# The mixing product of a beat of windowed attention placed between the turns and the layer products

### What does this kernel compute?

```python
q, k, v = heads(x @ Wq + bq), heads(x @ Wk + bk), heads(x @ Wv + bv)   # 8 heads, 32 and 16 wide
scores = stack([einsum('bhsd,bhsd->bhs', q, kp[:, :, w:w + S]) for w in range(65)], -1) * scale
p = softmax(where(valid, scores + rel_bias, NEG), axis=-1)
out = sum(p[..., w, None] * vp[:, :, w:w + S, :] for w in range(65))   # the mixing
res = out @ Wo + bo
xs = layer_norm(x + res, ln1_g, ln1_b)
xs = layer_norm(xs + relu(xs @ W_lin + b_lin), ln2_g, ln2_b)
```

### Which lines change?

The call of the mixing product moves from the end of TensorE's beat to the place between the turns and the layer products. No product, wait or buffer is added or taken away, and the other engines' programs are the same.

```diff
                     turn(t)
+                    if t:
+                        mix(t - 1)
                     layers(t)
                     for x in due(t)[1:]:
                         product(x)
-                    if t:
-                        mix(t - 1)
```

### What does the profiler show before the change?

One profiled execution on the slowest core, in us unless ns is written; L12 is line 12 of the kernel. 1 busy time (PEld: TensorE's weight loads), 2 busy tenths in 40 slices (PEclk: granted clock), 3 DMA queues, 4 the chain that ended last, 5 costly groups with the idle time before them and its releaser, 6 DMA issues. The chain is left out here.

```text
span 1401.7 us, 41322 instructions
## 1 busy us (share of the span) xinstructions
PE 1163.2 (83%) x13526; PEld 781.7 (56%) x13527; DVE 975.7 (70%) x2315; ACT 759.9 (54%) x1980; POOL 709.8 (51%) x758
## 2 busy tenths in 40 slices
PE   3983398999989898799978888887788989799944
PEld 1552144444444443465655555566587978699943
DVE  4996889888898964567777776777656665344425
ACT  1221545454555533578867667665566656477730
POOL 3000287777877884012166645555156767555530
PEclk9997599999999999999999999999899999899975
DMA  3000100000000001321111112113112222222228
GB/s 132 0 0 17 32 1 1 0 0 0 0 0 0 0 1 52 112 47 30 42 50 42 53 32 69 46 47 98 53 52 67 74 76 80 76 66 67 67 70 318
DMA packets 69646, 69.04 MB, mean 49 GB/s; under 512 B 13791, under 2 KB 58719, under 8 KB 69111
## 3 DMA queue, kind: packets, MB, share of 16 engines
q1 hardware_dynamic: 58487, 44.70, 12.0%
q0 software_dynamic: 8704, 18.11, 3.9%
q10 hardware_dynamic: 2304, 4.20, 0.8%
HBM read 31.49 MB, written 24.61 MB: 40 GB/s over the span
## 5 line engine op out<-in xcount | busy, mean ns | idle before, releaser
L2056 ACT ACTIVATE XA<-a_ps,e_b 128x128 f32<-128x128 f32 x576 | 165.0, 369 | 114.2 <-PE a_ps L1690 108.5
L1898 ACT ACTIVATE a_E<-a_E,a_nm 128x96 f32<-128x96 f32 x512 | 148.8, 363 | 89.0 <-DVE a_nm L2175 88.8
L1468 POOL DMA_INDIRECT picks<-XA x144 | 140.7, 977 | 95.7 <-ACT XA L2050 72.4
L477 POOL TENSOR_TENSOR s_pc<-s_wide,VP 128x512 f32<-128x512 f32 x112 | 143.1, 1278 | 61.3 <-ACT s_wide L556 55.3
L1700 PE MATMUL a_pt<-e_shared,XA 128*128 x1152 | 161.8, 284 | 12.9 <-ACT XA L2056 9.4
L710 PE MATMUL s_pbc<-s_AT,s_sel 120*128 120x512 bf16 x400 | 134.5, 386 | 31.5 <-ACT s_wide L556 16.8
L1690 PE MATMUL a_ps<-XA 128*128 128x128 f32 x1152 | 158.3, 281 | 2.8 <-DVE XA L2417 2.7
L468 POOL TENSOR_TENSOR s_acc<-s_acc,s_pb 128x512 f32<-128x512 f32 x112 | 142.3, 1271 | 22.0 <-DVE s_pb L639 21.5
L1700 PEld LDWEIGHTS a_pt<-e_shared,XA 128*128 128x128 f32 x1152 | 143.0, 195 | 17.6 <-issue 15.5
L721 PE MATMUL s_pout<-s_pa,s_opT 128*128 128x512 f32 x288 | 151.6, 608 | 0.0
L1690 PEld LDWEIGHTS a_ps<-XA 128*128 128x128 f32 x1152 | 143.6, 196 | 8.3 <-issue 7.3
(11 more groups left out here) (298 smaller groups left out, 2410.5 us busy)
## 6 DMA issues: line engine op xcount, KB each, us to landing
a_V<-a_VT SPq DMA_DIRECT2D x176, 68.0 KB, 2.5
XA<-slots SPq DMA_DIRECT2D x144, 66.0 KB
c_y<-picks SPq DMA_DIRECT2D x16, 512.0 KB
X<-in_x SPq DMA_DIRECT2D x8, 512.0 KB, 8.3
out<-c_o ACTq DMA_DIRECT2D x16, 256.0 KB
picks<-XA POOLq DMA_INDIRECT x144
slots<-in_c_pad SPq DMA_DIRECT2D x32, 66.0 KB
e_w<-in_w SPq DMA_DIRECT2D x1, 2048.0 KB, 7.8
```

Of the source, the lines that this page charges most:

```text
L477: nc.gpsimd.tensor_tensor(prod_c[k][:].rearrange("p (a b) -> p a b", a=HALF), wide[k][:].rearrange("p (a b) -> p a b", a=HALF), window(n, ...
L1468: nc.gpsimd.indirect_dma_start(out=picks[ph], out_offset=bass.IndirectOffsetOnAxis(ap=block_rows[j][:, P:P + 1].bitcast(U32), axis=0), in_ ...
L1898: act.activation(E[t % 2][:, o, :], E[t % 2][:, o, :], ACT.Exp, bias=nm[:, t % 2, o:o + 1]).then_inc(powered, 1)
L2056: ins = act.activation(hT[j % 2][:, q * P:(q + 1) * P], p_h[j % 2][:, q * P:(q + 1) * P], ACT.Gelu, bias=ew.b1[:, bass.ds(e, 1), q:q + 1]. ...
```

### How long did it take before?

| | us |
|---|---|
| median of 3 runs (lowest, highest) | 1407.22 (1403.95, 1417.57) |
| the profiled execution's own time, its span | 1403.52, 1401.7 |
| busy over the span: TensorE products, weight loads | 1163.2, 781.7 |
| busy over the span: VectorE, ScalarE, GpSimd | 975.7, 759.9, 709.8 |
| from 810 to 860 us: TensorE products, VectorE, ScalarE | 39.93, 34.63, 32.20 of 50.00 |
| from 860 to 910 us: TensorE products, VectorE, ScalarE | 43.18, 37.73, 32.69 of 50.00 |

### Faster or slower?

Run time went up by 0.93%.

| | before | after |
|---|---|---|
| median of 20 runs, us (lowest, highest) | 1405.47 (1397.76, 1417.57) | 1418.47 (1408.41, 1428.44) |
| profiled execution, us; its span | 1403.52; 1401.7 | 1413.72; 1411.9 |
| attention: first scores to last turned mixed rows, us | 561.0 to 1006.0 | 560.0 to 1018.1 |

The kernel became slower: the ratio of after to before is 1.0093, with a 95% interval of 1.0071 to 1.0114. In the two profiled executions the attention lasts 445.0 and 458.1 us, 13.1 us more, while the spans differ by 10.2 us: the loss arises there.

A forecast was written before the change was run, and what follows sets the result against it. The prediction took attention to be bound by a ring of TensorE with VectorE and ScalarE through the shared banks. Its terms, 5.2 - 2.2 - 1.5 = +1.5 us, gave 1409 us, no change, range 1397 to 1421 us.

The forecast's parts named there:

- the sum behind it: Attention beats: 5.2 us of cost less gains of 2.2 and 1.5 us, giving +1.5 us.
- the waits for VectorE give up some of their time: Before the layer products: 0.74 us of mixing fits into 11 beats' waits, but most returns as longer waits for emptying.
- seven second-centring beats at 0.74 us: Centring beats without a wait ahead: product, copy and scores each come 0.74 us later, costing 5.2 us.
- credited only 1.5 us: First-variance beats waiting for VectorE: a gain of 0.25 us in each of 6, about 1.5 us.
- The gain at the linear product: Where the linear product waits for GpSimd, 3 beats: up to 0.74 us gained each, 2.2 us.
- Putting nothing down for the later projections: Products behind the layer products come later, and VectorE's work with them; no cost was counted.
- The rival that was named: Later layer products expose bank emptying in some 39 beats: 29 us more, 1436 us; slower by over 1% had chance 0.19.

### Why the time came out inside the range, and why the reasons given were mostly wrong

The forecast was 1409 us, no change, between 1397 and 1421; 1418.47 was measured, 0.93% slower than before. The range held by its width, with 2.5 us left to its upper end, and not by the sum behind it: +1.5 us stands against +13 us.

The main cause is the order of two other engines' programs. It has two parts that the runs separate. (Each beat carries one of four layer products in turn: first variance, linear, second centring, second variance. The late projection is the one that TensorE makes behind them.)

First, TensorE's layer products in the beat of the second variance start a run of ScalarE almost without gaps, some 4.8 us long, that ends with a copy of mixed rows and with the square on which the first variance of the next beat waits. The mixing used to fill TensorE's time behind these products; put ahead of them it delays them by its 0.74 us, and ScalarE waits: 7.9 us for these products after the change, 0.9 before. With the mixing ahead in these beats alone (and the division early in them) the kernel took 1412.53 us, 1.0035 times the time before (1.0018 to 1.0053); ScalarE's wait was 9.8 us, and TensorE's wait for the square rose from 3.7 to 8.8 us. In the change itself the end of that run is waited for by the next mixing, through the copy: 4.8 us in place of 0.6.

Second, the late projection now ends the beat, and VectorE takes it before it divides the mixed rows; TensorE's turning of these rows then waited 10.2 us in place of 2.1. With the division put ahead of the take, the change cost 0.57% in place of 0.93%, and that wait was 0.9 us; the intervals of the two ratios overlap. Where the mixing stood behind the layer products but ahead of the projection, the same order of VectorE's made 1.0114 out of 1.0036, and there the intervals are apart (1.0080 to 1.0148, 1.0012 to 1.0061).

Step by step:

- That the waits for VectorE give up some of their time and that longer waits for the emptied shared banks take it back was right: 33.2 to 23.2 us on one side, 10.5 to 24.7 us on the other.
- The price put on this, seven second-centring beats at 0.74 us, +5.2 us, was near as a wait (3.1 to 8.7 us for ScalarE's copy that empties the bank, though over 11 beats) and wrong as a loss: with the mixing ahead in the first-variance and second-centring beats alone, and the division early in them, the kernel took 0.9999 times the time before (0.9974 to 1.0025). The waits for VectorE were 12.3 us shorter there, and the square's 3.7 us were gone; the prediction had credited only 1.5 us.
- The gain at the linear product, 2.2 us, did not come to the time. Its wait for GpSimd fell from 3.6 to 0.2 us, but adding these beats to those of the second variance left the ratio at 1.0045 against 1.0035.
- Putting nothing down for the later projections, and VectorE's work with them, was a step that failed. VectorE takes them in order ahead of the division: 0.36% between 1.0093 and 1.0057, and 0.78% where the mixing stood behind the layer products.
- The beat of the second variance had no term at all. In the waits before, ScalarE's run showed only as the wait of the first variance for its square, 3.7 us over 6 beats. That term alone is 0.35%.
- The rival that was named, emptying exposed in three beats of four at 29 us, did not come: the emptying rose by 14.2 us, and the waits for VectorE fell by 10.0.

Something stays open. The two parts, 0.35% and 0.36%, do not make up the whole 0.93%, and TensorE's waits do not add up to the time. In the attention of the profiled executions TensorE idled 69.4 us before and 77.5 after the change, but only 63.3 to 70.9 us in the six kernels tried; what is longer there is its busy time, 385 to 395 us in place of 376.6 for the same products, at mean granted clocks of 0.92 to 0.94 in place of 0.95, that is with more of it at the lower level of 1.2 GHz. Over all executions a lower clock is not the price of the mixing ahead in the beats of the second variance: the median granted clock was 0.932 there and 0.930 in the runs of the kernel before beside it. It may be a part of the 1.0114, where it was 0.924 to 0.929 against a median of 0.930. With both the layer products' old place and the early division, the kernel still took 1.0036 times the time before, with 387.7 us of busy time at 0.93. No run separates the clock from the order.

### What carries over to other kernels?

When work moves within one engine's order, list every engine that reads what the moved work stood behind, and follow its program to the next thing that the first engine waits for. Here ScalarE's wait for the delayed products, 0.9 us before and 7.9 after, told the costly beats; before the change a wait of 3.7 us over 6 beats was the only sign of that run in TensorE's waits. A wait that grows is not a loss until the waits that shrank in the same beats are set against it. If a producer is moved ahead, try moving its consumer ahead in the other engine's program too: here the early division took 1.0093 to 1.0057, and 1.0114 to 1.0036 in another place. The Trainium skill, page "Perfetto Trace Analysis", section "Optimization Strategy", says to find the gaps on the engine in question and what blocks it there; the runs here agree in that the blockers lay in other engines' programs, but the largest gap (33.2 us, the waits for VectorE) was not where the time was decided: with 12.3 us less of it the kernel took 0.9999 times the time before.

### What did the runs show that was not expected?

Two halves of one change behaved oppositely: the beats with the longest waits took the mixing ahead for nothing (0.9999), and beats with hardly a wait of TensorE's before paid 0.45%. And in one execution each, the same 9396 products of the attention took 376.6 us of TensorE before and 387.7 us with the mixing between the layer products and the late projection and the division early, at mean granted clocks of 0.95 and 0.93.
